# Cross-attention on one core: GpSimd's subtraction waits for q_rot, v's low part moves, and the key stack gets 128 columns a head

## The diff under test

There are four edits. POOL's subtraction on line 1071 waits, while there are still units to project, for q_full of the same slot. DVE's low part of v is taken from the end of slot g = 2 and put into slot g = 3, behind DVE's own p_part subtraction. k_stack gets 128 columns for each head in place of 77, POOL clears the 51 new ones once, the DMAs write the first 77, and the score matmul uses all 128 as weights and so writes 128 partitions, of which ACT still reads 77. SP also waits for `ready`, which now counts to 4.

```diff
--- before.py
+++ after.py
@@ -707,7 +707,7 @@
     k_hi_groups = k_hi_dram.rearrange("(g j d) (b s) -> b j d g s", j=J, d=HD, s=S)
     v_batch = v_dram.rearrange("(b s) d -> b s d", s=S)
 
-    READY = 3
+    READY = 4
 
     with ExitStack() as ctx:
         sb = lambda name, shape, dt=F32: ctx.enter_context(nc.sbuf_tensor(name, shape, dt))
@@ -721,7 +721,7 @@
         q_rot = sb("q_rot", [P, T])
         q_part = sb("q_part", [P, G, 2, T], F16)
         q_stack = sb("q_stack", [STACK, G, J, T], F16)
-        k_stack = sb("k_stack", [STACK, 2, H, S], F16)
+        k_stack = sb("k_stack", [STACK, 2, H, P], F16)
         k_diag = sb("k_diag", [P, 2, G, J * S], F16)
         v_sb = sb("v_sb", [S, 2, D])
         v_part = sb("v_part", [S, 2, H, 2 * HD + 1], F16)
@@ -793,6 +793,7 @@
         @block.sync
         def _(sp):
             sp.wait_ge(zeroed, 1)
+            sp.wait_ge(ready, READY)
 
             def load_diagonal(b, par):
                 for j in range(J):
@@ -854,7 +855,7 @@
                     wait_from_first(sp, scored, 4 * (b - 2) + 4)
                     settle(t)
                     for part, src in enumerate((k_hi_heads, k_hi_heads, k_lo_heads)):
-                        sp.dma_start(k_stack[part * HD:(part + 1) * HD, par, :, :], src[b]).then_inc(k_got[par], 16)
+                        sp.dma_start(k_stack[part * HD:(part + 1) * HD, par, :, 0:S], src[b]).then_inc(k_got[par], 16)
                 if g == 3 and t.batch_ok(-1):
                     b, half, par = t.batch(-1)
                     wait_from_first(sp, stored[par], 16 * 2 * half)
@@ -900,7 +901,7 @@
                     if not t.steady:
                         wait_from_first(pe, exped, s - 4)
                     for j in range(J):
-                        mm = nc.tensor.matmul(score_ps[0:S, j, :], k_stack[:, par, J * h + j, :], q_stack[:, h, j, :],
+                        mm = nc.tensor.matmul(score_ps[:, j, :], k_stack[:, par, J * h + j, :], q_stack[:, h, j, :],
                                               start=True, stop=True)
                     mm.then_inc(scored, 1)
 
@@ -1047,6 +1048,7 @@
         @block.gpsimd
         def _(pool):
             nc.gpsimd.memset(k_stack[3 * HD:STACK, :, :, :], -1.0).then_inc(ready, 1)
+            nc.gpsimd.memset(k_stack[0:3 * HD, :, :, S:P], 0.0).then_inc(ready, 1)
             nc.gpsimd.memset(v_part[:, :, :, HD:HD + 1], 1.0).then_inc(ready, 1)
             pool.wait_ge(ready, READY)
 
@@ -1068,6 +1070,8 @@
 
                 if t.has(4):
                     pool.wait_ge(p_hi, s - 3)
+                    if t.has(0):
+                        pool.wait_ge(q_full, s + 1)
                     nc.gpsimd.tensor_tensor(p_part[:, g % 2, 1, LO_V:J, :], probs[:, g % 2, LO_V:J, :],
                                             p_part[:, g % 2, 0, LO_V:J, :], ALU.subtract).then_inc(p_lo_p, 1)
 
@@ -1115,6 +1119,13 @@
                     nc.vector.tensor_tensor(p_part[:, u, 1, 0:LO_V, :], probs[:, u, 0:LO_V, :], p_part[:, u, 0, 0:LO_V, :],
                                             ALU.subtract).then_inc(p_lo_v, 1)
 
+                if g == 3 and t.batch_ok(0):
+                    b, half, par = t.batch(0)
+                    dve.wait_ge(v_hi, b + 1)
+                    nc.vector.scalar_tensor_tensor(
+                        out=v_part[:, par, :, HD + 1:2 * HD + 1], in0=v_sb[:, par, :].rearrange("s (h d) -> s h d", d=HD),
+                        scalar=v_gain[0:S, :], in1=v_part[:, par, :, 0:HD], op0=ALU.mult, op1=ALU.subtract).then_inc(v_lo, 1)
+
                 if t.has(-7):
                     inp.low(dve, t)
 
@@ -1142,13 +1153,6 @@
                     wait_from_first(dve, max_t, s - 1)
                     nc.vector.tensor_reduce(maxima[:, :, :].rearrange("p j q -> p q j"),
                                             score_ps[:, :, 0:J * S].rearrange("p q (j k) -> p q j k", k=S), AX.X, ALU.max).then_inc(max_red, 1)
-
-                if g == 2 and t.batch_ok(0):
-                    b, half, par = t.batch(0)
-                    dve.wait_ge(v_hi, b + 1)
-                    nc.vector.scalar_tensor_tensor(
-                        out=v_part[:, par, :, HD + 1:2 * HD + 1], in0=v_sb[:, par, :].rearrange("s (h d) -> s h d", d=HD),
-                        scalar=v_gain[0:S, :], in1=v_part[:, par, :, 0:HD], op0=ALU.mult, op1=ALU.subtract).then_inc(v_lo, 1)
 
             run(dve, slot)
```

## The program it belongs to

```python
h = rmsnorm(x, norm_w)
q = (h @ Wq.T).reshape(B, Td, H, D)
kv = (encoder_out @ Wkv.T).reshape(B, Te, 2, H, D)
k, v = (kv[:, :, 0], kv[:, :, 1])
q = rope(q, decoder_offset, D)
k = rope(k, 0, D)
scores = jnp.einsum('bqhd,bkhd->bhqk', q, k) * scale
attn = jax.nn.softmax(scores, axis=-1)
out = jnp.einsum('bhqk,bkhd->bqhd', attn, v).reshape(B, Td, d)
out = out @ Wo.T
return residual + out
```

## Baseline

| | us |
|---|---|
| median of 3 runs | 1622.72 |
| lowest and highest | 1622.1, 1623.74 |
| the profiled execution, its own time | 1620.18 |
| its span, from first to last instruction | 1618.4 |

### Profiler output for the unedited kernel

One profiled execution on the slowest core, in us unless ns is written; L12 is line 12 of the kernel. 1 busy time (PEld: TensorE's weight loads), 2 busy tenths in 40 slices (PEclk: granted clock), 3 DMA queues, 4 the chain that ended last, 5 costly groups with the idle time before them and its releaser, 6 DMA issues. The chain is left out here.

```text
span 1618.4 us, 34120 instructions
## 1 busy us (share of the span) xinstructions
PE 1340.6 (83%) x11592; PEld 726.7 (45%) x11592; DVE 1269.6 (78%) x1696; ACT 898.7 (56%) x1202; POOL 902.6 (56%) x738
## 2 busy tenths in 40 slices
PE   2876765888888888888888898888888888888887
PEld 1533422444444444444444444444444444444444
DVE  3855745888888888888888888888888888888874
ACT  2612424666656665666666666666565656565553
POOL 1334644666666566656666665666565656565552
PEclk9998877899999999999999999999999999999999
DMA  3531444576766666666666766666666666675532
GB/s 120 178 108 52 122 98 100 125 153 141 155 155 153 140 137 140 149 151 147 151 149 152 155 145 137 149 139 151 147 151 146 151 144 138 145 142 129 125 102 92
DMA packets 310827, 221.09 MB, mean 137 GB/s; under 512 B 230416, under 2 KB 284816, under 8 KB 302576
## 3 DMA queue, kind: packets, MB, share of 16 engines
q1 hardware_dynamic: 307984, 215.29, 58.7%
q10 hardware_dynamic: 2784, 5.05, 0.9%
HBM read 92.16 MB, written 43.65 MB: 84 GB/s over the span
## 5 line engine op out<-in xcount | busy, mean ns | idle before, releaser
L1071 POOL TENSOR_TENSOR p_part<-probs,p_part 77x1536 f16<-77x1536 f32 x128 | 429.4, 3355 | 36.9 <-ACT p_part L1034 36.8
L917 PE MATMUL a_ps<-h_t,wq 128*128 128x512 f16 x1536 | 409.1, 423 | 4.3 <-PEq L225 2.9
L982 PE MATMUL b_ps<-wo,o_part 128*128 128x512 f16 x1464 | 337.2, 380 | 18.5 <-DVE o_part L1131 18.4
L1020 ACT ACTIVATE probs<-score_ps,scales 77x2048 f32<-77x2048 f32 x128 | 251.2, 1963 | 71.0 <-PE score_ps L903 52.8
L917 PEld LDWEIGHTS a_ps<-h_t,wq 128*128 128x128 f16 x1536 | 166.3, 108 | 235.1 <-issue 93.4
L1067 POOL TENSOR_TENSOR sin_part<-swapped,consts 128x512 f32<-128x512 f32 x128 | 163.0, 1274 | 192.5 <-DVE swapped L1126 192.5
L1138 DVE TENSOR_TENSOR q_rot<-cos_part,sin_part 128x512 f32<-128x512 f32 x128 | 180.6, 1411 | 108.8 <-POOL sin_part L1067 108.8
L1034 ACT ACTIVATE p_part<-probs 77x2048 f16<-77x2048 f32 x128 | 243.0, 1898 | 0.0
L1059 POOL TENSOR_TENSOR q_part<-q_rot,q_part 128x512 f16<-128x512 f32 x128 | 148.2, 1158 | 114.3 <-ACT q_part L1014 114.3
L982 PEld LDWEIGHTS b_ps<-wo,o_part 128*128 128x128 f16 x1464 | 133.9, 98 | 167.3 <-DVE o_part L1131 21.6
L1008 ACT ACTIVATE max_row<-a_ps 16x128 f16<-16x128 f16 x120 | 31.9, 266 | 302.6 <-PE a_ps L995 302.6
(11 more groups left out here) (107 smaller groups left out, 1894.0 us busy)
## 6 DMA issues: line engine op xcount, KB each, us to landing
q_stack<-q_part SPq DMA_DIRECT2D x756, 64.0 KB, 2.1
x_in<-x SPq DMA_DIRECT2D x32, 1024.0 KB, 5.9
res<-x SPq DMA_DIRECT2D x32, 1024.0 KB, 5.1
out<-res SPq DMA_DIRECT2D x64, 512.0 KB, 3.2
v_sb<-v_dram SPq DMA_DIRECT2D x32, 154.0 KB
k_stack<-k_hi_dram SPq DMA_DIRECT2D x64, 77.0 KB, 6.1
c_nat<-ctx SPq DMA_DIRECT2D x19, 256.0 KB, 2.8
v_dram<-v_row ACTq DMA_DIRECT2D x19, 256.0 KB, 2.2
```

The lines of the kernel that those rows point to most:

```text
L917: mm = nc.tensor.matmul(a_ps[:, :], wq[:, w, k, g * P:(g + 1) * P], h_t[:, t.parity, h, k, :], start=(k == 0 and w == 0 and h == 0), stop= ...
L982: mm = nc.tensor.matmul(projection_bank(t, 0)[:, :], o_part[:, par, o, k, j * P:(j + 1) * P], wo[:, w, k, :], start=(k == 0 and o == 0 and ...
L1020: nc.scalar.activation(probs[:, g % 2, :, :], score_ps[0:S, :, :], ACT.Exp, scale=exp_scale[0:S, :]).then_inc(exped, 1)
L1071: nc.gpsimd.tensor_tensor(p_part[:, g % 2, 1, LO_V:J, :], probs[:, g % 2, LO_V:J, :], p_part[:, g % 2, 0, LO_V:J, :], ALU.subtract).then_i ...
```

## Measured

Faster: a run takes 7.7% less time than it did.

The changed kernel takes 1498.05 us (median of 4 runs, 1494.97 to 1499.46) against 1622.8 us for the kernel before on the same chip: a ratio of 0.923, with a 95% interval of 0.921 to 0.924. That is 18 us above the forecast of 1480 and inside its own range and the wide one.

The account below looks back on a forecast made before the run. Blocked VectorE steps cost two slots in four; SyncE's queue limits next, 42.4 to 37.7 us a batch. 136.3 + 7 + 3 - 3.8 = 142.5 off 1620.2 gives 1477.7, 1480 on the median's footing; range 1455 to 1510, 8 in 10 1420 to 1530.

Parts of the forecast that it names:

- The stalls: VectorE's q_rot and v_part, blocked by GpSimd once a batch: q_rot falls from 3.57 to 0.69 us, v_part from 3.35 to 0.74.
- SyncE is late next: SyncE's DMA queue can give only its 4.16 us pause per batch of 41.94, so it becomes the next limit; chance 0.54.
- Rival A: SyncE's queue gives way and the VectorE and GpSimd ring of 36.1 us a batch rules: 1434 us, chance 0.25.
- the floor: SyncE's queue per batch: 41.94 - 4.16 = 37.8, with a 0.1 hop left and 0.2 off another max_row wait: 37.7 us.
- Ahead of the stretch: Before the regular batches: 7 us gained from two blocked q_rots and one v_part, 3.8 lost to SyncE's wait at the start.
- The ring's growth: GpSimd and VectorE loop of an ordinary slot: GpSimd's wait adds 0 to 0.23 us, taken as 0.1, giving 8.85.
- The columns: TensorE's score weight loads with 128 columns: 98 instead of 125 ns, 0.11 us a slot, costed at nothing.
- Rival B: One slot a batch still drops to TensorE's lower clock: 39.6 us a batch, 1536 us, chance 0.10.
- My price of the lower clock: TensorE's loss in the blocked stretch of a batch: 15.16 - 2.88 - 8.75 = 3.53 us.
- D: The wait spreads TensorE's pauses until no slot gets the upper clock: 50.1 us a batch, 1840 us, chance 0.02.
- Rival C: v's low part on VectorE is blocked in its new place too: 38.7 us a batch, 1510 us, chance 0.05.
- E: The change does nothing, if p_part did not block the long q_rots: 1623 us, chance 0.02.

Follow-up runs that it names:

- the seven loads moved: Changed kernel with three k_stack and four k_diag loads issued from ScalarE's queue instead of SyncE's: 1443.7 us, ratio 0.890.
- the four pairs: 128 against 77 columns: kernel before 1624.7/1622.8 us; changed kernel 1498.05/1491.8; seven loads on ScalarE 1443.7/1441.2; that plus GpSimd's q_part held 1425.6/1426.3.

## Afterwards

### Why the prediction was right, and where it was off

**The stalls.** That q_rot and v_part stand still behind GpSimd's running instruction is shown: with the wait alone, every q_rot takes 0.69 us. The Trainium skill, page "SBUF — State Buffer", section "Who interferes with whom", says that a VectorE instruction with two inputs in SBUF contends with a GpSimd instruction that reads SBUF, that the port pair they share is an exclusive lock, and that the order of issue decides who blocks. The end times in the earlier trace rows and in the run with the move alone (0.56 us after p_part) agree.

**SyncE is late next.** This step carried the forecast, and it held: 74 us for six DMAs in the changed kernel, none in the kernel before, and 54 us back (1498.05 to 1443.7) when seven go elsewhere. Rival A, that the queue gives way, fell. The Trainium skill, page "DMA: Bandwidth & Descriptors", section "Issuing engines are not separate DMA queues", calls the time that it takes to initiate a DMA usually small relative to the DMA. For this queue that does not hold: a DMA that lands after 2.1 us holds it for 0.64.

**What was mis-sized: the floor.** I took 37.7 us a batch. q_rot of g=3 comes at 329.40 and, 29 batches on, at 1443.39: 38.4. The missing 0.7 us, 29 x 0.7 = 20 us, is most of the 21.3 by which the span's fall of 121.2 stayed under the sum of 142.5; between the medians the gap is 18. The rows' own durations were right to 0.2 us a batch. The hop that I left in place of the pause was 0.1 us; it is 0.72 and 0.24 in turn, 0.48 on average. I also took off 0.2 for a wait ahead of another max_row. That gap did shrink, from 0.45 to 0.36 (897.62 to 897.98) and 0.24 in turn, but the queue's gaps outside the pause did not in sum: they are 4.31 us in the batch of the earlier trace rows, and 4.20 and 4.51 in the two batches up to 955.32. These two terms make 0.6 of the 0.7. What SyncE does in these gaps no row names; that the longer hop comes every second batch, as the turn of the hardware loop does, is an observation and was not tried.

**The other terms.** Ahead of the stretch, 331.88 - 329.40 = 2.5 us against 7 - 3.8 = 3.2 forecast (the bound of 8.4 counted one blocked v_part there; there were two, at 283.18 and 323.07); behind it 57.0 - 53.8 = 3.2 against 3 (the span's end after the last q_rot of g=3, 1618.4 - 1561.40 and 1497.2 - 1443.39). With 29 x (42.4 - 38.4) = 116 the sum is 121.7 us; the span fell by 121.2. The ring's growth by the new wait was 0.17 us a slot (8.75 to 8.92), within my 0 to 0.23; the hop from q_rot to p_part, taken as 0.1, is 0.15 in the kernel with the wait alone (816.01 to 816.16). v's low part costs 0.65 in its slot (9.57 - 8.92), with 0.74 forecast.

**The columns** were costed at nothing because SyncE would cover them, and they save nothing. The cover was only half of the reason: with SyncE out of the way they still give nothing, and the slot stays at the length of the ring of VectorE and GpSimd, in which the score loads have no place.

**Rival B** came in part. Some batches still have a stretch of 13.33 us at clock 0.87, after TensorE has waited for h_t. Since the sum over batches stays at SyncE's step, it was not an addition to the time; with the seven loads moved the stretches shown run at 1.00. The sign that I named, 1.00 in all four slots, did not come. My price of the lower clock, 3.5 us a batch in B and D, was read from one batch. The blocked stretch in the next batch of the kernel before:

```profile
841.21:854.80 13.59, 10.33 (x87) 5.34 (x85) 10.49 (x11) 5.67 (x8) 6.18 (x5) 0.87 0.45 125
```

In the middle of the run such stretches take about 15.2 us at 0.77 and 13.6 at 0.87 in turn, so 3.5 was right for every other batch, and the same sum gives 13.59 - 2.88 - 8.75 = 1.96 for the rest. The forecast's sum went by the floor and did not use this price. Rival C came in part too (v_part up to 1.7 us) and is covered likewise. D and E did not happen.

### What to carry to other kernels

Before a stall is priced, look for what else has only a little slack in the same period, the queue that issues the DMAs included: its rows carry no busy share on the page, and their sum over one period is a floor. When several edits end at the same floor, time each alone and also with the floor lowered; here one edit did all of the gain, another was worth 43 us only after seven loads had gone elsewhere, and the third saved nothing in any of the four pairs. To show that a queue is the limit, add the same small work to it before and after the change.

### What was not expected of the hardware

GpSimd keeps its turn. In the kernel with the wait alone, v_part lasted 3.64 us, from 817.28 to 820.92, through two GpSimd instructions in a row, p_part (to 819.26) and q_part (to 820.38), though VectorE was waiting when the first one ended. A blocked VectorE instruction can thus lose the time of two GpSimd instructions in a row.

k_stack's loads, which now write rows with gaps, land later. The DMA issues between 500 and 1300 us of the changed kernel, with KB and us to landing:

```profile
k_stack<-k_hi_dram SPq DMA_DIRECT2D x42, 77.0 KB, 6.9
```

The same row in the kernel before with the columns alone, and then in the changed kernel without the columns:

```profile
k_stack<-k_hi_dram SPq DMA_DIRECT2D x38, 77.0 KB, 6.8
```

```profile
k_stack<-k_hi_dram SPq DMA_DIRECT2D x42, 77.0 KB, 6.2
```

It was 6.2 us in the kernel before. So the rows with gaps go with the later landing, and the closer packing of all transfers does not; k_stack is needed three slots later.
